# Attention softmax sums: reciprocal over four columns and widening on POOL, and an earlier copy on ScalarE

## The chip, the cores and the metric

The kernel runs on one core of a Trainium2 chip. The metric is device time in microseconds (us) for one execution of the whole program, as the median over runs.

## What is computed

`x` has 8 batches of 1024 nodes with 64 features, `adj` is a 1024 x 1024 mask. Two graph layers follow each other, each with a residual sum and a layer norm. The first (pairs of nodes and hyper-edges) ends about a fifth of the way into the program and the change does not reach it, apart from one semaphore's name. The second is graph attention, with 8 heads whose results are joined, and then an output layer of the same form:

```python
def gat_layer(x, graph, W, b):
    h = x @ W
    s = jnp.einsum('bnd,bmd->bnm', h, h) * graph
    s = jnp.where(s == 0.0, NEG_INF, s)
    a = jax.nn.softmax(s, axis=2)
    return jnp.einsum('bnm,bmd->bnd', a, h) + b
heads = jax.vmap(lambda W, b: gat_layer(flow_x, graph, W, b))(Wh, bh)
cat = jnp.moveaxis(heads, 0, 2).reshape(B, N, H * D)
x = jax.nn.leaky_relu(cat, negative_slope=0.01)
out = gat_layer(x, graph, W_out, b_out)
return jax.nn.leaky_relu(out, negative_slope=0.01)
```

The change concerns the division by the sums of the softmax.

## The kernel before, in words

The attention runs as 72 units, numbered v from 0: 8 batches times 8 heads, then the output layer of 8 batches. A unit has eight tiles t of 128 rows of the 1024 x 1024 scores. The order of work is written out by hand for each engine: every engine has a function `unit(v)` that is a loop over t with its own steps, and semaphores tie the engines together. The units are software-pipelined, so that while unit v computes its scores, unit v-1 is weighed, normalised, projected and copied. Each tile index t of an engine's `unit` is a place in its queue.

**TensorE (PE)** runs, at t: the scores of tile t+2 (`scores`, line 826; two PSUM buffers, so it waits for the mask of the tile before the last), for unit v-1 the weighing of x by the probabilities, and the transposes of tiles 4 to 7 (`turn`, line 839). The weighing has two halves of the columns. The lower half (cc = 0, line 856, in fp16 parts turned by DMA) is done in four parts: two at t = 7 of its own unit, two at t = 0 of the next. The upper half (cc = 1, line 861) follows at t = 1 and t = 3. `make_y` (lines 886, 887) computes the next unit's y in two halves at t = 0 and 2; the second waits for VectorE to have emptied the first. `repeat_inverse` (line 868) at t = 4 transposes the tile `rinv`, which holds the inverse sums widened to 128 x 512, into PSUM. `project` (line 878) at t = 5 multiplies the normalised result by the head's weights.

**VectorE (DVE)** masks the scores and takes the row minimum (`mask`, line 1368), adds a constant to it for tiles 0 to 3 (`shift`, line 1372), copies half of every transposed tile (line 1380), and for unit v-1 adds the two halves of the lower sums (`fold_sum`, line 1395, t = 0), empties the y halves (`take_y`, lines 1412, 1414, t = 1 and 3), multiplies by the widened inverse (`normalise`, line 1402, t = 4) and inverts the sums (`invert`, line 1387): cc = 0, the sums of tiles 0 to 3, at t = 6 of its own unit; cc = 1 at t = 2 of the next. `invert` is one reciprocal over 256 columns whose input is four sums, each read 64 times.

**ScalarE (ACT)** computes the exponentials with their sums (`exp`, line 453), fp16 copies of tiles 0 to 3 (`hi`, line 462), half of every transposed tile (line 470), and takes results out of PSUM: `take_sum(v - 1, 0)` copies the lower rows of the first half (`low_sum`, line 477) once PE has weighed it, and `fold_sum` on VectorE waits for that copy; `take_sum(v - 1, 1)` copies the second half (`osum`, line 481); `take_proj` the projection (lines 488, 490). The exponential of tile 0 waits for `invert(v - 1, 0)` and that of tile 4 for `invert(v - 1, 1)`, since they overwrite the sums that these read. A mask of tile t waits for the exponential of tile t-2, whose input buffer it reuses. In ScalarE's order `take_sum(v - 1, 0)` stands at t = 0, after the exponential of tile 1.

**POOL (GpSimd)** subtracts the fp16 copies of tiles 0 to 3 from the probabilities (`low_part`, line 1619, writes `d_lo`), copies the next weights after the first of these (line 1625), adds the two fp16 parts of x (`sum_parts`, line 1631, writes `xs`), and then runs the leaky relu of unit v-1 (`leaky`, lines 1611 and 1614).

**SP** issues the DMA transposes of `d_hi` and `d_lo` of tiles 0 to 3 in turn (lines 275, 278); PE's first weighing of the unit waits for all eight.

Two kinds of units are longer than the plain ones. In eight units PE also multiplies the joined heads of a finished batch by the output layer's weights (`make_h`, line 897, four parts at t = 0 to 3; the first waits for VectorE's copy of the last transposed tile). In eight units PE also transposes a batch for the output layer (line 934, at t = 3), after VectorE's second `y_lo`. One unit has both.

Of the kernel before, what the change touches and what calls it, by code (L numbers as in the profile page):

```python
# [27 lines left out]
ALU, ACT, AX = mybir.AluOpType, mybir.ActivationFunctionType, mybir.AxisListType  # L28
RMAX = bass.bass_isa.ReduceOp.max

P = 128
B = 8
N = 1024
F = 64
T = N // P
# [3 lines left out]
HEADS = 8  # L39
# [15 lines left out]
def residual_graph_layers(nc, a, out):  # L55
    ctx = ExitStack()
    with ctx:  # L57
        sems = {}

        def s(name):  # L60
            if name not in sems:
                sems[name] = ctx.enter_context(nc.semaphore(name))
            return sems[name]

        def sb(name, shape, dt=FP32, c=ctx):
            return c.enter_context(nc.sbuf_tensor(name, shape, dt))


        ident = sb("ident", [P, P])
# [42 lines left out]
        av_all = sb("av_all", [P, P], c=L0)  # L112
# [58 lines left out]
        d_lo = sb("d_lo", [P, 4, N], FP16)  # L171
        sums = sb("sums", [P, T])
        rinv = sb("rinv", [P, HALF])
        cur_scale = sb("cur_scale", [P, 1])
        osum = sb("osum", [P, HALF])
        onorm = sb("onorm", [P, HALF])
# [112 lines left out]
        def _(act):  # L289
# [148 lines left out]
            def started(v):  # L438
                return not isinstance(v, int) or v > 0
# [16 lines left out]
            def hi(v, t):  # L456

                act.wait_ge(s("probs"), 8 * v + t + 3)
                if t == 0 and started(v):
                    act.wait_ge(s("turned"), 128 * v)  # L460
                act.nop(nofuse=True)
                act.activation(d_hi[:, t, :], probs[:, t, :], ACT.Copy).then_inc(s("d_hi"), 1)  # L462

            def copy(v, t):

                act.wait_ge(s("pT"), 4 * v + t - BY_DMA + 1)
                if t == BY_DMA:
                    act.wait_ge(s("pv"), 8 * v + 8)
                act.nop(nofuse=True)
                act.activation(pt[:, T // 2:T, t % 4 * P:t % 4 * P + P], ps[:, 5, :].rearrange("p (m n) -> p m n", n=P), ACT.Copy).then_inc(s("copied_b"), 1)  # L470

            def take_sum(v, cc):

                act.wait_ge(s("pv"), 8 * v + 4 * cc + 12)
                act.nop(nofuse=True)
                if cc == 0:
                    act.activation(low_sum[F:P, :], ps[F:P, 6, :], ACT.Copy).then_inc(s("osum"), 1)  # L477
                else:
                    act.wait_ge(s("normed"), v + 1)
                    act.nop(nofuse=True)  # L480
                    act.activation(osum[:, QUART:HALF], ps[:, 6, 0:QUART], ACT.Copy).then_inc(s("osum"), 1)

            def take_proj(v, out_unit):
                act.wait_ge(s("projected"), v + 2)
                act.wait_ge(s("cat"), 2 * v + 2)
                act.nop(nofuse=True)
                if out_unit:
                    act.activation(zc[:].rearrange("p c (g n) -> p g c n", g=2), ps[:, 6:8, :].rearrange("p g (c n) -> p g c n", c=2), ACT.Identity, scale=z_scale[:], bias=b_out[:]).then_inc(s("z"), 1)  # L488
                else:
                    act.activation(zc[:].rearrange("p c (g n) -> p g c n", g=2), ps[:, 6:8, :].rearrange("p g (c n) -> p g c n", c=2), ACT.Identity, scale=1.0 / XS, bias=bh[:, bass.ds(v % HEADS, 1)]).then_inc(s("z"), 1)  # L490

            def take_y(v, cc):

                act.wait_ge(s("y"), 2 * v + cc + 1)
                if not isinstance(v, int) or v >= 2:
                    act.wait_ge(s("scores"), 8 * (v - 1) + 1)
                act.nop(nofuse=True)
                act.activation(at(y_hi, v % 2, slice(cc * HALF, cc * HALF + HALF)), ps[:, 7, :], ACT.Copy).then_inc(s("y_hi"), 1)  # L498

            def take_h(q, cc):  # L500

                if cc == 0:
                    act.wait_ge(s("h_made"), 2 * q + 4)
                    act.nop(nofuse=True)
                half = slice(cc * HALF, cc * HALF + HALF)
                high = ax[0:F, q, half] if isinstance(q, int) else ax[0:F, bass.ds(q, 1), half].squeeze(1)
                act.activation(high, ps[cc * F:cc * F + F, 4, :], ACT.Copy, scale=h_inv[cc * F:cc * F + F, :]).then_inc(s("h_hi"), 1)

            def take_back(b):

                act.wait_ge(s("h_t"), b + 1)
                act.activation(x2[:, b], ps[:, 7, :].bitcast(FP16), ACT.Copy).then_inc(s("h_x2"), 1)

            def unit(v, first=False, last=False, out_unit=False, h_batch=None, prev_out=None, next_out=None, back=None):
                prev_out = out_unit if prev_out is None else prev_out
                for t in range(T):
                    if t == 4 and back is not None:
                        take_back(back)
                    if t < BY_DMA:
                        hi(v, t)  # L520
                    if t == 3 and not last:
                        take_y(v + 1, 1)
                    if t == 4 and not first:
                        take_sum(v - 1, 1)
                    if t == 4 and h_batch is not None:
                        take_h(h_batch, 0)
                        take_h(h_batch, 1)
                    if t == 6 and not first:
                        take_proj(v - 1, prev_out)
                    if t < 7:  # L530
                        exp(v, t + 1)
                    elif not last:
                        exp(v + 1, 0)
                    if t == 0 and not first:
                        take_sum(v - 1, 0)
                    if t >= BY_DMA:
                        copy(v, t)

# [17 lines left out]
            with act.Fori(1, HEADS + 1) as v:  # L556
                unit(v)
# [31 lines left out]
        def _(pe):  # L589
# [10 lines left out]
            for q in range(2 * BP):  # L600
# [9 lines left out]
                for i in range(4):  # L610
                    t = (q % 2) * 4 + i
# [114 lines left out]
            pair_scores(1)  # L726
            pe.wait_ge(s("pair_t_out"), 2)
            pe.wait_ge(s("pair_tanh"), 8)
            pe.wait_ge(s("neg_ident"), 1)

            def slots(tag, start, end):
                pe.sem_inc(s(tag + "diff"), 1)
# [130 lines left out]

            def repeat_inverse(v):

                pe.wait_ge(s("rinv"), 2 * v + 4)
                for i in range(4):
                    last = nc.tensor.transpose(ps[:, 7, i * P:i * P + P], rinv[:, i * P:i * P + P], ident[:])  # L868
                last.then_inc(s("rinv_rows"), 1)
# [134 lines left out]
            v = v0 + B - 1  # L1004
# [18 lines left out]
        def _(dve):  # L1023
            v = nc.vector
# [186 lines left out]
                link(v.tensor_tensor(tse[t % 2], se, mask_n[:, t, :].unsqueeze(1).to_broadcast([P, B, E]), ALU.add))  # L1211
                link(v.tensor_reduce(se_max[:, t, :], tse[t % 2], axis=AX.X, op=ALU.max))
            dve.wait_ge(s("se_made"), 1)
            v.tensor_scalar(av_all[:], ident[:], -1.0, None, ALU.mult).then_inc(s("neg_ident"), 1)

            def slots(tag, start, end):

# [164 lines left out]
            def invert(v, cc):  # L1382
                dve.wait_ge(s("probs"), 8 * v + 4 * cc + 6)
                dve.wait_ge(s("rinv_rows"), v + 1)
                where = rinv[:].rearrange("p (c i g f) -> p c g i f", c=2, g=2, f=F)[:, cc]
                total = sums[:, 4 * cc:4 * cc + 4].rearrange("p (g i) -> p g i", g=2)
                nc.vector.reciprocal(where, total.unsqueeze(3).to_broadcast([P, 2, 2, F])).then_inc(s("rinv"), 1)  # L1387

            def fold_sum(v):

# [127 lines left out]

            v = v0 + B - 1
            invert(v, 1)  # L1520
            fold_sum(v)
            add_output(0)
# [19 lines left out]
        def _(pool):  # L1542
            g = nc.gpsimd
# [77 lines left out]
            def next_weights(v):  # L1621

                pool.wait_ge(s("projected"), v + 1)
                pool.nop(nofuse=True)
                g.tensor_copy(w2[:], w_heads[:, bass.ds(v % HEADS, 1), :].squeeze(1)).then_inc(s("w2"), 1)

            def sum_parts(v, b):

                pool.wait_ge(s("pv"), 8 * v + 8)
                pool.nop(nofuse=True)  # L1630
                g.tensor_tensor(xs[:], at(x2, b, slice(None), slice(0, F)), at(x2, b, slice(None), slice(F, P)), ALU.add).then_inc(s("xs"), 1)
# [4 lines left out]
            def unit(v, b, prev=None, weights=False):  # L1636

                for t in range(BY_DMA):
                    low_part(v, t)
                    if t == 0 and weights:  # L1640
                        next_weights(v - 1)
                sum_parts(v, b)
                if prev is not None:
                    back, slot = prev
                    for cc in range(2):
                        pool.wait_ge(s("h_made"), 2 * back + cc + 1)
                        pool.wait_ge(s("cat"), 2 * v + cc)
                        leaky(v - 1, cc, slot)
# [18 lines left out]
            for b in range(1, B):  # L1667
                pool.wait_ge(s("h_x2"), b + 1)
                unit(v0 + b, b, (B, b - 1))


# ---- launch: one core
# [31 lines left out]
```

## Time and profile before

| | us |
|---|---|
| median of 3 runs | 2182.66 (2182.41 to 2184.97) |
| the profiled execution | 2181.25 |
| its span, first to last instruction | 2179.0 |
| busy: PE / DVE / ACT / POOL | 1855.4 / 1768.8 / 1486.8 / 1372.3 |
| share of the span | 85% / 81% / 68% / 63% |
| DVE reciprocals of line 1387, 144 in all | 251.3 |
| mean granted TensorE clock | 0.966 of full |

A group's row gives the line, engine, operation and tiles, the busy time, the mean of one instruction, and the idle time of the engine just before them with what ended it. A timeline row gives start, duration and, in square brackets, the idle time before it and its releaser. Idle time of an engine costs something only where it lies on the ring of waits that sets the period of a unit, so the units are read one at a time.

### The profile page before, as it was taken

What the parts mean: (1) busy time and instruction counts of PE and PEld (TensorE: products, weight loads), DVE (VectorE), ACT (ScalarE), POOL (GpSimd) and SP (SyncE); (2) the same over time, 40 slices, a digit from 0 to 9 for tenths busy, and PEclk for the clock granted to TensorE, in tenths of its full rate; (3) what the DMA queues carried; (4) which work ended last, traced back from release to release, by engine and by line L of the source; (5) the groups of instructions that cost most, each with busy time, mean ns of one, the idle gap of its engine ahead of it and who ended that gap; (6) DMA issues with size and microseconds to landing.
All of it is one profiled execution on the core that took longest, in us unless ns stands there. A gap on an engine that the chain in (4) does not pass through costs nothing. (4 is left out here: it accounts for less than half of the span.)

```text
span 2179.0 us, 40087 instructions
## 1 busy us (share of the span) xinstructions
PE 1855.4 (85%) x10446; PEld 986.2 (45%) x10446; DVE 1768.8 (81%) x2831; ACT 1486.8 (68%) x2262; POOL 1372.3 (63%) x820
## 2 busy tenths in 40 slices
PE   7887666289999999999999999999999999888884
PEld 4443222145445454544545455454544545444442
DVE  4459995788878887887888788788878878887877
ACT  3214444387877886787787678778777877877783
POOL 0118996267766765776676577567667757765662
PEclk9989998599999999999999999999999999999997
DMA  8000000064544454454445445444544544544453
GB/s 214 18 1 0 0 0 2 10 115 78 101 92 78 86 107 77 77 102 91 77 92 101 77 80 105 84 77 92 100 77 82 110 78 78 103 90 78 78 85 70
DMA packets 635431, 166.97 MB, mean 77 GB/s; under 512 B 631921, under 2 KB 633201, under 8 KB 635377
## 3 DMA queue, kind: packets, MB, share of 16 engines
q1 hardware_dynamic: 629824, 165.10, 39.9%
q10 hardware_dynamic: 5552, 1.20, 0.4%
q8 instruction: 28, 0.46, 0.1%
q14 instruction: 27, 0.21, 0.0%
HBM read 13.13 MB, written 2.10 MB: 7 GB/s over the span
## 5 line engine op out<-in xcount | busy, mean ns | idle before, releaser
L1368 DVE CUSTOM_DVE_ANT_0 masked<-ps,adj_mask,cur_scale 128x1024 f32<-128x1024 f32 x576 | 725.6, 1260 | 120.4 <-PE ps L826 113.3
L1619 POOL TENSOR_TENSOR d_lo<-probs,d_hi 128x1024 f16<-128x1024 f32 x288 | 614.9, 2135 | 87.6 <-ACT d_hi L462 71.6
L1611 POOL TENSOR_SCALAR zm<-zc 128x512 f32<-128x512 f32 x142 | 272.5, 1919 | 441.3 <-ACT zc L490 378.4
L453 ACT ACTIVATE probs<-masked,shift 128x1024 f32<-128x1024 f32 x288 | 327.8, 1138 | 153.3 <-DVE rinv L1387 150.8
L453 ACT ACTIVATE probs<-masked,neg_max 128x1024 f32<-128x1024 f32 x288 | 328.8, 1142 | 65.3 <-DVE rinv L1387 64.8
L861 PE MATMUL ps<-pt,xs 128*64 128x256 f32 x2304 | 279.4, 384 | 95.3 <-DVE osum L1395 95.3
L826 PE MATMUL ps<-ax,y_hi 128*128 (+1 forms) x1152 | 347.6, 384 | 1.6 <-ACT ax L544 1.4
L826 PE MATMUL ps<-ax,y_lo 128*128 (+1 forms) x1152 | 344.9, 381 | 0.0
L839 PE MATMUL ps<-ident,probs 128*128 128x128 f32 x2304 | 304.3, 275 | 24.1 <-DVE ax L1421 14.9
L462 ACT ACTIVATE d_hi<-probs 128x1024 f16<-128x1024 f32 x288 | 303.5, 1054 | 15.2
L839 PEld LDWEIGHTS ps<-ident,probs 128*128 128x128 f32 x2304 | 265.0, 142 | 104.3 <-issue 53.9
L861 PEld LDWEIGHTS ps<-pt,xs 128*64 128x64 f32 x2304 | 165.1, 136 | 213.9 <-issue 142.2
L1387 DVE RECIPROCAL rinv<-sums 128x256 f32<-128x256 f32 x144 | 251.3, 1745 | 0.0
L1380 DVE COPY pt<-ps 128x512 f32<-128x512 f32 x288 | 198.5, 689 | 5.7 <-PE ps L839 3.0
L470 ACT ACTIVATE pt<-ps 128x512 f32<-128x512 f32 x288 | 169.3, 588 | 43.5 <-PE ps L839 43.4
L1614 POOL TENSOR_TENSOR cat<-zc,zm 128x512 f32 (+1 forms) x142 | 180.7, 1272 | 23.8 <-POOL zm L1611 21.1
L826 PEld LDWEIGHTS ps<-ax,y_lo 128*128 (+1 forms) x1152 | 113.3, 98 | 137.9 <-issue 3.3
L856 PE MATMUL ps<-pt_hi,x 128*128 128x512 f16 x576 | 171.4, 379 | 0.1
L856 PE MATMUL ps<-pt_lo,x 128*128 128x512 f16 x576 | 171.3, 379 | 0.0
L826 PEld LDWEIGHTS ps<-ax,y_hi 128*128 (+1 forms) x1152 | 96.1, 98 | 143.4 <-issue 97.6
L1395 DVE TENSOR_TENSOR osum<-ps,low_sum 64x256 f32<-64x256 f32 x144 | 60.1, 417 | 98.9 <-ACT low_sum L477 97.9
L1414 DVE TENSOR_TENSOR y_lo<-ps,y_hi 128x512 f32 (+1 forms) x144 | 99.2, 689 | 7.5 <-ACT y_hi L498 0.8
(257 smaller groups left out, 2373.4 us busy)
## 6 DMA issues: line engine op xcount, KB each, us to landing
pt_hi<-d_hi SPq DMA_TRANSPOSE x288, 3.3
pt_lo<-d_lo SPq DMA_TRANSPOSE x288, 3.3
adjT<-in_adjT SPq DMA_DIRECT2D x8, 512.0 KB, 7.2
tmp_d<-in_adj SPq DMA_DIRECT2D x8, 512.0 KB, 3.8
x_nat<-in_x SPq DMA_DIRECT2D x8, 256.0 KB, 7.9
out<-x SPq DMA_DIRECT2D x4, 512.0 KB, 4.5
mask_t<-in_HT SPq DMA_DIRECT2D x2, 256.0 KB, 4.4
w_all<-in_WhT ACTq DMA_DIRECT2D x2, 256.0 KB, 6.4
```

The costliest lines, as they stand in the source:

```text
L453: act.activation(probs[:, t % 4, :], masked[:, t % 2, :], ACT.Exp, scale=-1.0, bias=(shift if t < BY_DMA else neg_max)[:, t % 2:t % 2 + 1] ...
L462: act.activation(d_hi[:, t, :], probs[:, t, :], ACT.Copy).then_inc(s("d_hi"), 1)
L826: last = nc.tensor.matmul(ps[:, 2 * (t % 2) + c, :], at(y, v % 2, slice(t * P, t * P + P)), at(ax, batch_of(v, out_unit), slice(c * HALF, ...
L839: last = nc.tensor.transpose(ps[:, 4 + m // 4, m % 4 * P:m % 4 * P + P], probs[:, t % 4, m * P:m * P + P], ident[:])
L856: last = nc.tensor.matmul(ps[:, 6, :], at(x2, batch_of(v, out_unit), m, slice(0, P)), w[:, m, :], start=(w is pt_hi and m == 0), stop=(w i ...
L861: last = nc.tensor.matmul(ps[g * F:g * F + F, 6, 0:QUART], xs[:, m, :], pt[:, m, g * QUART:g * QUART + QUART], start=(m == 0), stop=(m == ...
L1368: nc.vector.tensor_tensor_reduce(out=masked[:, t % 2, :], in0=ps[:, 2 * (t % 2):2 * (t % 2) + 2, :].rearrange("p a b -> p (a b)"), in1=adj ...
L1380: nc.vector.tensor_copy(pt[:, 0:T // 2, t % 4 * P:t % 4 * P + P], ps[:, 4, :].rearrange("p (m n) -> p m n", n=P)).then_inc(s("copied"), 1)
L1387: nc.vector.reciprocal(where, total.unsqueeze(3).to_broadcast([P, 2, 2, F])).then_inc(s("rinv"), 1)
L1611: g.tensor_scalar(zm[:], zc[:, cc, :], 0.0, -0.99, ALU.min, ALU.mult).then_inc(s("zm"), 1)
L1614: g.tensor_tensor(where, zc[:, cc, :], zm[:], ALU.add).then_inc(s("cat"), 1)
L1619: g.tensor_tensor(d_lo[:, t, :], probs[:, t, :], d_hi[:, t, :], ALU.subtract).then_inc(s("d_lo"), 1)
```

## The change

Three edits. `invert` computes the reciprocal of four sums into a new tile `inverse` of 128 x 8 and signals as before; the exponentials that wait for it are unchanged. POOL's new function `widen` copies these four columns, each 64 times, into `rinv`: cc = 0 after the `d_lo` of tile 1, cc = 1 after the `d_lo` of tile 2, and both for the last unit at the end of POOL's program; `repeat_inverse` on PE waits for POOL instead of VectorE. On ScalarE `take_sum(v - 1, 0)` moves to before the exponential of tile 1, right after `hi` of tile 0. A semaphore is freed by letting the negated identity of the first layer signal `av_all_made`, which it finds at 1, instead of `neg_ident`.

```diff
+        inverse = sb("inverse", [P, T])
...
                     if t < BY_DMA:
                         hi(v, t)
+                    if t == 0 and not first:
+                        take_sum(v - 1, 0)
...
                         exp(v + 1, 0)
-                    if t == 0 and not first:
-                        take_sum(v - 1, 0)
                     if t >= BY_DMA:
...
-            pe.wait_ge(s("neg_ident"), 1)
+            pe.wait_ge(s("av_all_made"), 2)
...
             def repeat_inverse(v):
 
-                pe.wait_ge(s("rinv"), 2 * v + 4)
+                pe.wait_ge(s("wide"), 2 * v + 2)
...
-            v.tensor_scalar(av_all[:], ident[:], -1.0, None, ALU.mult).then_inc(s("neg_ident"), 1)
+            v.tensor_scalar(av_all[:], ident[:], -1.0, None, ALU.mult).then_inc(s("av_all_made"), 1)
...
             def invert(v, cc):
                 dve.wait_ge(s("probs"), 8 * v + 4 * cc + 6)
                 dve.wait_ge(s("rinv_rows"), v + 1)
-                where = rinv[:].rearrange("p (c i g f) -> p c g i f", c=2, g=2, f=F)[:, cc]
-                total = sums[:, 4 * cc:4 * cc + 4].rearrange("p (g i) -> p g i", g=2)
-                nc.vector.reciprocal(where, total.unsqueeze(3).to_broadcast([P, 2, 2, F])).then_inc(s("rinv"), 1)
+                nc.vector.reciprocal(inverse[:, 4 * cc:4 * cc + 4], sums[:, 4 * cc:4 * cc + 4]).then_inc(s("rinv"), 1)
...
+            def widen(v, cc):
+
+                pool.wait_ge(s("rinv"), 2 * v + cc + 3)
+                pool.wait_ge(s("rinv_rows"), v + 1)
+                pool.nop(nofuse=True)
+                where = rinv[:].rearrange("p (c i g f) -> p c g i f", c=2, g=2, f=F)[:, cc]
+                narrow = inverse[:, 4 * cc:4 * cc + 4].rearrange("p (g i) -> p g i", g=2).unsqueeze(3).to_broadcast([P, 2, 2, F])
+                g.tensor_copy(where, narrow).then_inc(s("wide"), 1)
...
                     if t == 0 and weights:
                         next_weights(v - 1)
+                    if t in (1, 2) and prev is not None:
+                        widen(v - 1, t - 1)
...
                 unit(v0 + b, b, (B, b - 1))
+            v = B * HEADS + B - 1
+            widen(v, 0)
+            widen(v, 1)
```

## Rows read from the trace of the kernel before

**Rows 1.** Stretches: length, busy us of each engine; a plain unit, make_h, transposed batch.

```profile
1302.45:1324.97 22.52, 20.74 (x126) 11.36 (x124) 19.73 (x34) 18.10 (x28) 16.21 (x10) 1.00 0.49 93
...
1202.01:1234.76 32.75, 29.63 (x159) 14.27 (x157) 21.85 (x36) 19.59 (x31) 16.27 (x11) 0.95 0.34 64
2044.26:2068.33 24.07, 20.77 (x133) 11.43 (x131) 19.53 (x33) 19.12 (x30) 15.97 (x10) 1.00 0.56 88
```

**Rows 2.** Who waited for whom, 440 to 2120 us: total, times, longest.

```profile
ACT probs L453 <- DVE rinv L1387: 214.0, 134, 2.5
...
PE ps L861 <- DVE osum L1395: 93.1, 62, 1.9
```

**Rows 3.** Timeline of PE, a plain unit: start, duration, instruction, idle time before.

```profile
1302.45 0.59 PE L826 MATMUL ps<-ax,y_hi 128*128 x2
...
1303.31 0.59 PE L856 MATMUL ps<-pt_hi,x 128*128 128x512 f16 x2
...
1307.99 1.95 PE L861 MATMUL ps<-pt,xs 128*64 128x256 f32 x16 [1.50 <-DVE osum L1395]
...
1311.19 0.39 PE L886 MATMUL ps<-ax,g_hi 128*128 x1 [0.28 <-DVE y_lo L1414]
...
1314.91 0.59 PE L826 MATMUL ps<-ax,y_lo 128*128 x2
1315.51 1.09 PE L839 MATMUL ps<-ident,probs 128*128 128x128 f32 x8
1316.43 0.60 PE L868 MATMUL ps<-ident,rinv 128*128 128x128 f32 x4
...
1324.97 0.59 PE L826 MATMUL ps<-ax,y_hi 128*128 x2
```

**Rows 4.** Timeline of DVE, the same unit: the mask of tile 3.

```profile
1307.78 1.28 DVE L1368 CUSTOM_DVE_ANT_0 masked<-ps,adj_mask,cur_scale 128x1024 f32<-128x1024 f32 x1
```

**Rows 5.** Timeline of ACT, the same unit: exponential of tile 1, copy of lower rows.

```profile
1305.02 1.14 ACT L453 ACTIVATE probs<-masked,shift 128x1024 f32<-128x1024 f32 x1
...
1306.28 0.59 ACT L477 ACTIVATE low_sum<-ps 64x512 f32<-64x512 f32 x1
```

**Rows 6.** Lines 1387 and 1508: count, duration ns min/median/max, first and last start.

```profile
L1387 DVE RECIPROCAL rinv<-sums x144: 1741/1746/1750, 449.8 to 2138.5; 128x256 f32<-128x256 f32 x144
...
L1508 DVE RECIPROCAL ln_var<-ln_var x2: 349/351/353, 2165.3 to 2170.7; 128x32 f32<-128x32 f32 x2
```

**Rows 7.** Timeline of PE, a unit with make_h: its first part, the lower weighing.

```profile
1204.06 1.94 PE L897 MATMUL ps<-cat,w_out 128*64 128x512 f32 x8 [1.02 <-DVE pt L1380]
1205.93 0.60 PE L856 MATMUL ps<-pt_hi,x 128*128 128x512 f16 x2
```

**Rows 8.** Timeline of ACT, the same unit: the copy of the lower rows.

```profile
1207.92 0.59 ACT L477 ACTIVATE low_sum<-ps 64x512 f32<-64x512 f32 x1 [2.11 <-PE ps L856]
1208.54 1.06 ACT L462 ACTIVATE d_hi<-probs 128x1024 f16<-128x1024 f32 x1
```

**Rows 9.** Timeline, last unit: exponential of tile 4, mask of tile 6.

```profile
2127.99 1.15 ACT L453 ACTIVATE probs<-masked,neg_max 128x1024 f32<-128x1024 f32 x1 [1.51 <-DVE rinv L1387]
...
2129.36 1.28 DVE L1368 CUSTOM_DVE_ANT_0 masked<-ps,adj_mask,cur_scale 128x1024 f32<-128x1024 f32 x1 [0.43 <-issue]
```

**Rows 10.** Lines of POOL: count, duration ns min/median/max, first and last start.

```profile
L1625 POOL COPY w<-w_heads x63: 283/293/311, 479.5 to 1946.0; 128x128 f32 x55, 128x128 f32<-128x128 f32 x8
...
L1611 POOL TENSOR_SCALAR zm<-zc x142: 1917/1918/1977, 470.7 to 2138.6; 128x512 f32<-128x512 f32 x142
...
L1619 POOL TENSOR_TENSOR d_lo<-probs,d_hi x288: 2119/2135/2157, 435.2 to 2126.6; 128x1024 f16<-128x1024 f32 x144
```

**Rows 11.** Timeline of POOL, the plain unit: d_lo of tiles 1 to 3.

```profile
1308.11 6.61 POOL L1619 TENSOR_TENSOR d_lo<-probs,d_hi 128x1024 f16<-128x1024 f32 x3
```

**Rows 12.** Timeline of SP, the plain unit: the last transpose issued.

```profile
1316.36 1.28 SPq L278 DMA_TRANSPOSE pt_lo<-d_lo  x1
```

**Rows 13.** Timeline of PE, an output unit: the transposed batch.

```profile
2057.36 0.62 PE L934 MATMUL ps<-ident,ax 128*128 128x128 f16 x8 [1.80 <-DVE y_lo L1414]
```

## Prediction

> **What bounds the kernel now.** I read the stretch view first, cut to one repetition of the attention loop, from one start of TensorE's score matmuls for tile 2 to the next. A plain unit takes 22.52 us, and no engine fills it: PE is busy 20.74, VectorE 19.73, ScalarE 18.10, POOL 16.21 [rows 1]. So the unit is a ring of waits, and the chain of waits that ended last, which covers only the end of the span, says nothing of it. Next comes the view of who waited for whom: ScalarE's exponentials stand 214.0 us for VectorE's reciprocals, and the weighing matmuls of the upper half stand 93.1 us for VectorE's fold of the sums [rows 2]. Third, the timelines of one unit. I count from S, the start of the scores of tile 2 (1302.45). PE starts weighing the lower half at S+0.86, waits 1.50 and starts the upper half at S+5.54, starts the second half of the next y at S+8.74 after waiting 0.28, and is back at S after 22.52 [rows 3]. VectorE masks tile 3 at S+5.33 [rows 4]. ScalarE starts tile 1's exponential at S+2.57 and the copy of the lower rows of the sums (low_sum) at S+3.83 [rows 5].
>
> The ring reads: reciprocal, exponential of tile 0, d_hi, exponential of tile 1, low_sum, fold, mask of tile 3, the two y operations, the matmuls of the next y, then PE's own order to the next unit's scores, their mask, a copy, the reciprocal. The change touches this ring twice.
>
> **The reciprocal.** One of 256 columns takes 1.746 us, one of 32 takes 0.351 [rows 6]: a line through both gives 6.2 ns a column and 0.15 us fixed, so four columns are an estimated 0.18 us. The bounds are 0.15 and 0.35, the row of 32. Taken: 0.18, which is nearer the small row. Removed are 1.57 us twice a unit, 226 us of VectorE in 144 calls. That is not the gain: VectorE has 2.8 us idle in a unit already.
>
> **What is late instead.** Tile 0's exponential no longer waits for the reciprocal, so ScalarE reaches the moved copy early and stands there until PE has weighed the lower half; that wait is new. Behind it in ScalarE's order stand tile 1's exponential and all later ones; VectorE's mask of tile 3 waits for that exponential, because it reuses the score buffer. Where today low_sum did wait for PE, it started 1.99 us after the weighing began (1205.93 to 1207.92) [rows 7, 8]. So low_sum starts at S+0.86+1.99 = S+2.85. The next ScalarE instruction came 0.62 later [rows 8], so tile 1's exponential starts at S+3.47, 0.90 later than today. From an exponential's start to the mask that it releases is 1.37 (2127.99 to 2129.36) [rows 9]: mask of tile 3 at S+4.84, against S+5.33. From that mask to the y matmuls is 3.41 today (1307.78 to 1311.19) [rows 3, 4]: S+8.25. This is 0.49 earlier.
>
> The other branch is no later: from low_sum to the upper weighing is 1.71 (1306.28 to 1307.99) [rows 3, 5], hence S+4.56, then 1.95 for it and 0.86 for scores, S+7.37, before S+8.25. After the y matmuls PE takes 13.78 to the next S. In it, the last scores pair before tile 4's transposes takes 0.60 instead of 0.43 (1314.91 to 1315.51, against 0.86 for two pairs) [rows 3]: PE stands 0.17 for tile 4's exponential, which itself stood for the second reciprocal. That stand goes. **A plain unit: 0.49 + 0.17 = 0.66 saved**, 21.86 us.
>
> Bounds per plain unit. At least 0.3, if the 0.17 stays and the chain to the y matmuls costs 0.2 more. At most 1.15: if the exponential did not hold the mask, it would follow the fold, 1.50 after low_sum (1306.28 to 1307.78) [rows 4, 5], at S+4.35, which saves 0.98, plus 0.17. This end shows that the two edits pull against each other: with the short reciprocal, low_sum could run at about S+2.85 anyway, and ahead of tile 1's exponential it only delays the latter. I take 0.66, since ScalarE runs in order and the wait is certain.
>
> **POOL's widening.** It adds two copies to 256 columns each. A copy of 128 columns takes 0.293; twice that is 0.59. Bounds: 0.29 (no growth) and 0.96 (half of a 512-column operation of 1.918) [rows 10]. Taken: 0.59, as the row of the same operation, so 1.2 a unit, which POOL's 6.3 idle us hold. The first stands between d_lo of tiles 1 and 2, the second between 2 and 3; behind them stand the later d_lo, xs and the leaky steps. Two covers matter. The d_lo of tiles 1 to 3 end at 1308.11+6.61 = 1314.72 and would end at 1315.9; SP, which takes its eight transposes in turn, issues the last one at 1316.36 [rows 11, 12]. Cover: 0.46; past it the next unit's weighing would be late. And PE's transposes of the widened tile start at 1316.43, 0.66 earlier then, 1315.77; the widened tile is ready at 1308.11 + 2·2.2 (a third of the 6.61 each) + 2·0.59 = 1313.7, if the second reciprocal, which VectorE runs right after the mask of tile 4, has ended by 1313.1; else POOL stands, with the d_lo of tile 3 behind it. Cover: 2.1. I put the widening at nothing on the path.
>
> The Trainium skill speaks against such a move: its page Perfetto Trace Analysis, section Optimizing Scalar/DVE Operations, says that GpSimd and VectorE share an SBUF read port, so that moving work between them might not help. The rows disagree so far: 288 d_lo operations of POOL took 2.119 to 2.157 us whatever VectorE did beside them, and 144 reciprocals 1.741 to 1.750 [rows 6, 10].
>
> **Other units.** Of 71 units from the second on, 56 are plain. Eight carry the output layer's input matmuls; seven of these alone (32.75 us, [rows 1]) start them after PE stood 1.02 for a copy that VectorE makes behind reciprocal and mask [rows 7]. Most of that goes, since only PE's own transposes hold the copy then: 0.93 taken, bounds 0.5 and 1.02. Eight transpose a batch back; seven of these alone (24.07 us, [rows 1]) stand 1.80 for y_lo, which stands behind the second reciprocal [rows 13]: between 0.66 and 0.66+1.57, taken 1.2, as ScalarE's y_hi feeds the same step. The one with both: 1.5. The first unit and the tail: 0, give or take 2, since POOL's last two copies run while PE still weighs. The renamed semaphore costs nothing, as the same instruction signals.
>
> **Sum.** 56·0.66 + 7·0.93 + 7·1.2 + 1.5 = 37.0 + 6.5 + 8.4 + 1.5 = 53.4. The profiled execution took 2181.25 us (span 2179.0), 1.4 under the median of 2182.66: 2127.8 for it, **2129** for the median. By the bounds: 56·1.15 + 16.4 = 81 gives 2102; 56·0.3 + 3.5 + 4.6 + 0.7 = 26 gives 2157.
>
> **Rivals.**
> - PE becomes the bound. If both of its waits went, a plain unit would be 22.52 - 1.50 - 0.28 - 0.17 = 20.57 [rows 3], 56·1.95 + 16 = 125 saved: 2057. For it: PE is the busiest. Against it: the moved copy waits for PE in every unit. Chance of 2057 to 2102: 0.12.
> - A smaller gain, 2157 to 2178, if the chain through tile 1's exponential loses 0.3 to 0.6 more than the rows show: 0.09.
> - No gain, 2178 to 2187: the new ScalarE wait takes the place of the old one whole (tile 1's exponential at S+4.1). For it: ScalarE is moved from one wait to another. Or one widening blocks VectorE for its 0.59 on the chain, which leaves 0.07 a unit. The latter is what the skill's sentence on the shared port would mean. Together 0.10, of it 0.03 for the port.
> - Slower: the widening reads four columns 64 times each, and no row shows such a read. At w us each, the tile is ready at 1312.5 + 2w; past w = 1.63 PE waits for it at 1315.77, and from w = 1.96 the unit is longer than today, by 2 us for each us. At 2.5 it would be 71·(2·0.87 - 0.66) = 77 more: 2259. Against it: 2.5 us is 9.8 ns a column, and the slowest of POOL's rows is 3.7 (1.918 over 512) [rows 10]. Chance 0.07.
>
> My forecast, 2102 to 2157, has 0.62. The range takes most of the smaller gain and part of the larger: 2080 to 2170. A difference of 0.2% (4.4 us) is about what can be told from none. Faster by more: 0.62 + 0.12 + 0.09 = 0.83; within: 0.09; slower: 0.08 (the slow widening, and 0.01 of the no-gain case).
>
> **What would show it.** Right: reciprocals at 0.18; the exponentials' waits for them gone; low_sum with about 1 us of idle time before it in plain units, put down to PE's weighing; plain units near 21.9; y matmuls preceded by a wait of about 0.9 for y_lo; POOL's copies near 0.6 and nobody waiting for them. Wrong: no idle time ahead of low_sum, a widening past 1.6 us, or a wait of PE for the widened tile.

## The result and the profile after

The changed kernel takes 2128.89 us, the median of four runs (2127.21 to 2130.18), against 2182.66 (2182.41 to 2184.97) for the kernel before: a ratio of 0.9751, 95% interval 0.9734 to 0.9768. The profiled execution took 2130.18 us, with a span of 2128.3; it is the slowest of the four. Most line numbers are off by one from those of before: scores L827, lower weighing L857, upper weighing L862, mask L1369, fold L1394.

The page, the busy times and the chain that ended last:

```profile
PE 1853.9 (87%) x10439; PEld 985.8 (46%) x10446; DVE 1567.0 (74%) x2831; ACT 1499.5 (70%) x2262; POOL 1416.8 (67%) x964
...
PE 64%; DVE 12%; issue 9%; ACT 6%; POOL 4%; SPq 1%; DMA 1%; DVEq 1%; ACTq 0%; POOLq 0%
```

VectorE's busy time fell by 201.8 us and POOL's rose by 44.5. The stretch view over one plain unit, one with make_h and one with a transposed batch (this stretch starts 1.18 us ahead of the unit's S), with the columns of [rows 1]:

```profile
1302.31:1324.30 21.99, 20.70 (x127) 11.35 (x125) 16.99 (x33) 18.29 (x28) 16.85 (x12) 1.00 0.51 95
1184.43:1214.55 30.12, 27.95 (x159) 13.24 (x156) 18.66 (x35) 19.81 (x30) 16.88 (x13) 1.00 0.37 70
2020.00:2042.79 22.79, 20.81 (x132) 11.45 (x130) 16.80 (x33) 19.23 (x30) 16.59 (x12) 1.00 0.54 93
```

A plain unit is 0.53 us shorter than in [rows 1], one with make_h 2.63 (0.95 between units at the full granted clock, see below), one with a batch 1.28. VectorE lost 2.74 us of work in a plain unit, and the unit got 0.53 of it. The two instructions that carry the change, by line (count, duration in ns min/median/max, first and last start):

```profile
L1633 POOL COPY rinv<-inverse x144: 386/396/411, 463.4 to 2091.2; 128x256 f32<-128x256 f32 x144
...
L1386 DVE RECIPROCAL inverse<-sums x144: 166/169/176, 453.2 to 2087.9; 128x4 f32<-128x4 f32 x144
```

Who waited for whom from 440 to 2080 us (total, times, longest), against [rows 2]:

```profile
ACT low_sum L478 <- PE ps L857: 89.4, 71, 3.2
...
PE ps L887 <- DVE y_lo L1413: 41.7, 56, 2.2
ACT probs L454 <- DVE inverse L1386: 41.3, 71, 1.0
...
PE ps L862 <- DVE osum L1394: 33.1, 63, 0.8
```

The exponentials' wait for reciprocals fell from 214.0 to 41.3 us and PE's wait for the fold from 93.1 to 33.1. The prediction's sign was that the exponentials' waits would be gone; 41.3 us are left, as ScalarE still stands 0.53 ahead of tile 0's exponential in most units. That costs a plain unit nothing, since ScalarE stands 1.05 behind it, ahead of low_sum. In their place stand ScalarE's wait for PE ahead of low_sum and PE's wait for y_lo. Nobody waits for the widened tile: POOL's line is in no row of this view. One plain unit, S = 1302.31, PE first (start, duration, instruction, idle time before):

```profile
1302.31 0.59 PE L827 MATMUL ps<-ax,y_hi 128*128 x2
...
1306.88 1.95 PE L862 MATMUL ps<-pt,xs 128*64 128x256 f32 x16 [0.52 <-DVE osum L1394]
...
1310.56 0.39 PE L887 MATMUL ps<-ax,g_hi 128*128 x1 [0.76 <-DVE y_lo L1413]
...
1313.84 0.61 PE L827 MATMUL ps<-ax,y_hi 128*128 x2
...
1314.71 1.04 PE L840 MATMUL ps<-ident,probs 128*128 128x128 f32 x8
1315.58 0.60 PE L869 MATMUL ps<-ident,rinv 128*128 128x128 f32 x4
...
1316.45 0.59 PE L827 MATMUL ps<-ax,y_lo 128*128 x2
1317.00 1.09 PE L840 MATMUL ps<-ident,probs 128*128 128x128 f32 x8
```

VectorE in the same unit: the mask of tile 3, the mask of tile 6, the copy of tile 4.

```profile
1307.14 1.28 DVE L1369 CUSTOM_DVE_ANT_0 masked<-ps,adj_mask,cur_scale 128x1024 f32<-128x1024 f32 x1 [0.51 <-ACT probs L454]
...
1315.05 1.28 DVE L1369 CUSTOM_DVE_ANT_0 masked<-ps,adj_mask,cur_scale 128x1024 f32<-128x1024 f32 x1 [0.85 <-PE ps L827]
...
1316.26 0.68 DVE L1381 COPY pt<-ps 128x512 f32<-128x512 f32 x1
```

ScalarE, the moved copy and tile 1's exponential:

```profile
1305.16 0.59 ACT L478 ACTIVATE low_sum<-ps 64x512 f32<-64x512 f32 x1 [1.05 <-PE ps L857]
1305.78 1.15 ACT L454 ACTIVATE probs<-masked,shift 128x1024 f32<-128x1024 f32 x1
```

POOL, the two copies that widen:

```profile
1310.32 0.40 POOL L1633 COPY rinv<-inverse 128x256 f32<-128x256 f32 x1
1310.68 2.14 POOL L1618 TENSOR_TENSOR d_lo<-probs,d_hi 128x1024 f16<-128x1024 f32 x1
1312.76 0.40 POOL L1633 COPY rinv<-inverse 128x256 f32<-128x256 f32 x1
```

PE in a unit with a batch, S = 2021.18, the transposed batch:

```profile
2033.00 0.62 PE L935 MATMUL ps<-ident,ax 128*128 128x128 f16 x8 [0.94 <-DVE y_lo L1413]
```

The chain to the next y is as forecast: low_sum at S+2.85, tile 1's exponential at S+3.47, mask of tile 3 at S+4.83, upper weighing at S+4.57, y matmuls at S+8.25. ScalarE stands 1.05 us ahead of low_sum, and VectorE then stands 0.51 for the exponential that the copy delays. Behind the y matmuls the unit takes 13.74 us, not the 13.61 that the prediction counted on.

### The profile page after: what moved, and what is told of

Its sections match the earlier page's. It is cut to its first block, busy times and chain, and to the rows that moved or that the text cites. A ratio compares the mean times of both kernels' runs of the same rounds, so it can differ in the third digit from the quotient of the medians.

```text
span 2128.3 us, 40492 instructions
## 1 busy us (share of the span) xinstructions
PE 1853.9 (87%) x10439; PEld 985.8 (46%) x10446; DVE 1567.0 (74%) x2831; ACT 1499.5 (70%) x2262; POOL 1416.8 (67%) x964
## 4 chain that ended last, share of the span: by engine, by line
PE 64%; DVE 12%; issue 9%; ACT 6%; POOL 4%; SPq 1%; DMA 1%; DVEq 1%; ACTq 0%; POOLq 0%
PE ps L827 18%; PE ps L840 12%; PE ps L857 12%; PE ps L862 6%; ACT probs L454 5%; DVE masked L1369 4%; PE ps L879 4%; PE ps L898 3%; PE ps L639 2%; POOL adjT L1573 2%; DVE y_lo L1413 2%; DVE y_hi L1411 2%; POOL tmp_d L1569 2%; PE ps L869 2%; PE ps L887 1%
## 5 line engine op out<-in xcount | busy, mean ns | idle before, releaser
L1369 DVE CUSTOM_DVE_ANT_0 masked<-ps,adj_mask,cur_scale 128x1024 f32<-128x1024 f32 x576 | 736.2, 1278 | 249.1 <-PE ps L827 200.5
L1618 POOL TENSOR_TENSOR d_lo<-probs,d_hi 128x1024 f16<-128x1024 f32 x288 | 615.2, 2136 | 93.0 <-ACT d_hi L463 93.0
L454 ACT ACTIVATE probs<-masked,shift 128x1024 f32<-128x1024 f32 x288 | 328.6, 1141 | 44.2 <-DVE inverse L1386 41.3
L827 PE MATMUL ps<-ax,y_hi 128*128 (+1 forms) x1152 | 348.6, 384 | 1.1 <-ACT ax L545 1.1
L827 PE MATMUL ps<-ax,y_lo 128*128 (+1 forms) x1152 | 345.4, 382 | 0.0
L862 PE MATMUL ps<-pt,xs 128*64 128x256 f32 x2304 | 279.4, 384 | 33.6 <-DVE osum L1394 33.6
L862 PEld LDWEIGHTS ps<-pt,xs 128*64 128x64 f32 x2304 | 165.1, 136 | 152.2 <-issue 89.1
L827 PEld LDWEIGHTS ps<-ax,y_lo 128*128 (+1 forms) x1152 | 113.5, 99 | 138.6 <-issue 4.4
L857 PE MATMUL ps<-pt_hi,x 128*128 128x512 f16 x576 | 171.4, 379 | 0.4 <-DMA pt_lo<-d_lo 0.4
L857 PE MATMUL ps<-pt_lo,x 128*128 128x512 f16 x576 | 171.3, 379 | 0.0
L827 PEld LDWEIGHTS ps<-ax,y_hi 128*128 (+1 forms) x1152 | 96.2, 98 | 143.6 <-issue 90.5
L1394 DVE TENSOR_TENSOR osum<-ps,low_sum 64x256 f32<-64x256 f32 x144 | 60.1, 417 | 72.3 <-ACT low_sum L478 71.3
L478 ACT ACTIVATE low_sum<-ps 64x512 f32<-64x512 f32 x72 | 42.6, 592 | 90.6 <-PE ps L857 90.6
```

The costliest lines, as they stand in the source:

```text
L454: act.activation(probs[:, t % 4, :], masked[:, t % 2, :], ACT.Exp, scale=-1.0, bias=(shift if t < BY_DMA else neg_max)[:, t % 2:t % 2 + 1] ...
L827: last = nc.tensor.matmul(ps[:, 2 * (t % 2) + c, :], at(y, v % 2, slice(t * P, t * P + P)), at(ax, batch_of(v, out_unit), slice(c * HALF, ...
L857: last = nc.tensor.matmul(ps[:, 6, :], at(x2, batch_of(v, out_unit), m, slice(0, P)), w[:, m, :], start=(w is pt_hi and m == 0), stop=(w i ...
L862: last = nc.tensor.matmul(ps[g * F:g * F + F, 6, 0:QUART], xs[:, m, :], pt[:, m, g * QUART:g * QUART + QUART], start=(m == 0), stop=(m == ...
L1369: nc.vector.tensor_tensor_reduce(out=masked[:, t % 2, :], in0=ps[:, 2 * (t % 2):2 * (t % 2) + 2, :].rearrange("p a b -> p (a b)"), in1=adj ...
L1618: g.tensor_tensor(d_lo[:, t, :], probs[:, t, :], d_hi[:, t, :], ALU.subtract).then_inc(s("d_lo"), 1)
```

## The experiments

The theory that I tested (A): three in-order queues make the ring, so the two edits overlap and even work against each other; each alone would gain by another route; the widening is hidden. Its rivals said that the move carries the gain, that the widening or the second reciprocal does, or that one more edit of order opens the next bound. Runs of one batch share a chip; the kernel before took 2184.14 us there for the first four (median of seven), 2183.46 for the last four.

### The reciprocal and the widening without the move

```diff
                     if t < BY_DMA:
                         hi(v, t)
-                    if t == 0 and not first:
-                        take_sum(v - 1, 0)
...
                     elif not last:
                         exp(v + 1, 0)
+                    if t == 0 and not first:
+                        take_sum(v - 1, 0)
```

> The changed kernel with ScalarE's copy of the lower rows back behind tile 1's exponential. Theory A (the narrow reciprocals give the gain, the move costs): low_sum still starts near S+2.85, because PE's weighing releases it, the mask of tile 3 then follows the fold at about S+4.35 instead of waiting for the exponential (S+4.83 in the changed kernel), and the next y matmuls start 0.47 earlier. Plain units 21.5 us instead of 21.99, total 2095 to 2103 us. Rival B (the move is a part of the gain): tile 1's exponential holds the copy back, low_sum starts near S+3.8 as before the change, plain units stay at 22.0 to 22.5, total 2130 to 2170 us.

Measured: 2102.13 us (2099.91 to 2103.9), ratio 0.9629 (0.9609 to 0.9649). This kernel, with less changed, is 26.8 us faster than the changed one. PE in a plain unit with S = 1312.81 and length 21.61:

```profile
1317.51 1.95 PE L862 MATMUL ps<-pt,xs 128*64 128x256 f32 x16 [0.65 <-DVE osum L1394]
...
1320.68 0.39 PE L887 MATMUL ps<-ax,g_hi 128*128 x1 [0.26 <-DVE y_lo L1413]
```

ScalarE in it:

```profile
1314.51 1.14 ACT L454 ACTIVATE probs<-masked,shift 128x1024 f32<-128x1024 f32 x1
...
1315.77 0.59 ACT L478 ACTIVATE low_sum<-ps 64x512 f32<-64x512 f32 x1
```

Tile 1's exponential starts at S+1.70 in place of S+3.47, and low_sum still starts at S+2.96, only 0.11 later than when it was moved ahead. The y matmuls start at S+7.87, 0.38 earlier than in the changed kernel. From the second unit's S to that of the 72nd the two profiled executions differ by 27.6 us: 20.7 in the 55 plain units, 7.1 in the seven with a batch (21.77 against 22.79), and on balance next to nothing in those with make_h (30.15 and 30.12 at the full clock). So the move costs what the delayed exponential holds up, as A has it.

### The move without the narrow reciprocal

```diff
                     if t < BY_DMA:
                         hi(v, t)
+                    if t == 0 and not first:
+                        take_sum(v - 1, 0)
...
                     elif not last:
                         exp(v + 1, 0)
-                    if t == 0 and not first:
-                        take_sum(v - 1, 0)
```

> The kernel before with only ScalarE's copy moved; the reciprocals stay at 256 columns on VectorE. Theory A: the copy no longer waits for tile 1's exponential, which the reciprocal delays, so low_sum starts near S+2.85 instead of S+3.83, the mask of tile 3 waits for the exponential at S+4.84 instead of S+5.33. The move alone then saves about 0.5 us a unit, total 2140 to 2155 us: each part alone saves, and together less than the sum. Rival B2 (the move only ever delays the exponential, so alone it costs): plain units 22.5 to 23.1, total 2183 to 2225 us.

Measured: 2142.08 us (2139.96 to 2144.81), ratio 0.9814 (0.9793 to 0.9835). ScalarE in a plain unit with S = 1306.57:

```profile
1306.57 1.15 ACT L453 ACTIVATE probs<-masked,shift 128x1024 f32<-128x1024 f32 x1 [2.10 <-DVE rinv L1387]
...
1309.42 0.59 ACT L477 ACTIVATE low_sum<-ps 64x512 f32<-64x512 f32 x1 [0.18 <-PE ps L856]
1310.03 1.15 ACT L453 ACTIVATE probs<-masked,shift 128x1024 f32<-128x1024 f32 x1
```

The wait of 2.10 us for the wide reciprocal is all there, yet low_sum starts at S+2.85 and tile 1's exponential at S+3.46, the same as in the changed kernel; the unit is 21.99 long, the same again. Once the copy stands ahead of the exponential, PE's weighing sets the time, and what the narrow reciprocal frees is spent ahead of low_sum (0.18 us of idle time becomes 1.05). What the reciprocals still bring, 13.2 us, comes for the most part from the other units: of the 12.0 us between the two unit starts in the profiled executions, 6.8 are in the units with make_h, 3.5 in those with a batch, 0.7 in the one with both and 1.0 in the plain ones. Those with a batch are 23.29 here and 22.79 in the changed kernel. In those with make_h PE still stands as in [rows 7], for a unit whose S is 1187.74:

```profile
1189.78 1.94 PE L897 MATMUL ps<-cat,w_out 128*64 128x512 f32 x8 [1.02 <-DVE pt L1380]
```

This is S+2.04; in the changed kernel these matmuls start at S+1.10. At the full clock such a unit takes 31.07 before and with the move alone, 30.15 with the reciprocals alone and 30.12 with both, so its gain is that of the reciprocals.

Together, saved against the kernel before: reciprocals alone 82 us, move alone 42, both 54.

### POOL's copies, twice and six times

```diff
-                pe.wait_ge(s("wide"), 2 * v + 2)
+                pe.wait_ge(s("wide"), n * (2 * v + 2))
...
-                g.tensor_copy(where, narrow).then_inc(s("wide"), 1)
+                for i in range(n):
+                    if i:
+                        pool.wait_ge(s("wide"), n * (2 * v + cc) + i)
+                        pool.nop(nofuse=True)
+                    g.tensor_copy(where, narrow).then_inc(s("wide"), 1)
```

With n = 2:

> The changed kernel, but POOL writes each half of the widened tile twice, the second write after the first has signalled (about 0.95 us instead of 0.40). Theory A (POOL's work is covered): the ring through repeat_inverse, project, the leaky steps and d_lo is 19.1 us + 2w, which with w = 0.95 is 21.0, below 21.99, so no change within 0.2%, 2125 to 2133 us. Rival C (GpSimd's copies hold VectorE up on the shared port, or delay the transposes): up to 1.1 us a unit more, 2150 to 2210 us.

Measured: 2128.75 us (2127.44 to 2129.2), ratio 0.9754 (0.9736 to 0.9772), plain units of 21.99: no difference from the changed kernel, with 0.93 us a half instead of 0.40. With n = 6:

> The changed kernel, but POOL writes each half of the widened tile six times in a chain (w about 0.40 + 5 times 0.55 = 3.15 us). Theory A: now the ring of 19.1 + 2w sets the unit: 25.4 us, and PE waits for the widened tile before it transposes it; total about 2130 + 70 times 3.4 = 2370 us (2330 to 2410). Rival D (the transposes by DMA give way first, or nothing waits): under 2250 us, and no wait of PE for POOL's copy.

Measured: 2385.88 us in one run. POOL in one unit, and then who waited:

```profile
1311.28 3.07 POOL L1637 COPY rinv<-inverse 128x256 f32<-128x256 f32 x6
```

```profile
PEld ps L869 <- POOL rinv L1637: 164.3, 53, 3.4
PE ps L869 <- POOL rinv L1637: 154.9, 54, 3.1
```

At 3.07 us a half, the prediction's slow-widening rival gives 0.66 - 2·(3.07 - 1.63) = -2.22, a unit of 24.7; the units at the full granted clock are about 24.9. Others are about 26.5, with matmuls at the lower granted clock behind PE's wait. So the cover is real. If a unit grows by 2 us for each us past it, as that rival has it, it ends near 1.6 us a half, where the prediction put it; at 0.40 us the copies lie far inside.

### The next bound: VectorE's half of y ahead of the mask of tile 3

Without the move, VectorE does the fold, then the mask of tile 3, then the first half of the next y, for which PE waits. This run puts the half of y ahead of the mask, on top of the first experiment:

```diff
                 for t in range(T):
...
+                    if t == 1 and not last:
+                        take_y(v + 1, 0)
                     if t < 6:
                         mask(v, t + 2)
...
-                    if t == 1 and not last:
-                        take_y(v + 1, 0)
```

> The kernel of the first experiment (copy behind tile 1's exponential), and VectorE empties the first half of the next y ahead of the mask of tile 3. There PE stood 0.65 for the fold and 0.26 for y_lo in a plain unit. Theory A: the 0.26 goes, but the mask of tile 3 ends near S+7.5, and through tiles 3 and 4's exponentials the transposes of tile 4 come at about S+12.0, where they stand already; so plain units stay at 21.5 to 21.65, total 2095 to 2103 us. Rival E (y_lo is all that holds PE): 0.26 a unit less, total 2080 to 2088 us.

Measured: 2087.41 us (2086.47 to 2089.64), ratio 0.9562 (0.9546 to 0.9578). Theory A, which expected ScalarE's chain through the delayed mask to eat the gain, was wrong here; the total is in rival E's range. PE in a plain unit, S = 1299.89, length 21.20:

```profile
1307.34 0.38 PE L887 MATMUL ps<-ax,g_hi 128*128 x1
...
1311.62 1.09 PE L840 MATMUL ps<-ident,probs 128*128 128x128 f32 x8
```

PE's wait ahead of the y matmuls (S+7.45) is gone, and tile 4's transposes start at S+11.73. A had put these transposes some 0.3 us too late. The plain unit shown gained 0.41, more than E's 0.26: from the start of the last scores pair to the y matmuls PE takes 0.43 here and took 0.85 in the first experiment, so that the wait cost 0.42, and the idle time in the row understates it. E's total came out in part by luck: the units with a batch got 0.37 longer (22.14 against 21.77), and four units with make_h ran at the lower granted clock in the profiled execution, against one.

The same edit on top of the changed kernel, with the move in place:

> The changed kernel (copy ahead of tile 1's exponential) with VectorE's y ahead of the mask of tile 3. PE's wait of 0.76 for y_lo should go. Theory A: tile 1's exponential still starts at S+3.47, and ScalarE's own chain then gives tile 4's exponential at about S+10.9 and its transposes at S+12.3 against 12.4, so little comes of it: 2116 to 2128 us, and it stays behind the kernel with the copy left in its place (2102). Rival F (the moved copy costs only by way of the mask of tile 3 and y): total 2085 to 2100 us, as good as with the copy left in its place.

Measured: 2125.09 us (2122.85 to 2127.64), ratio 0.9737 (0.9721 to 0.9753); units of 21.76. PE, S = 1295.25:

```profile
1307.55 1.09 PE L840 MATMUL ps<-ident,probs 128*128 128x128 f32 x8 [0.67 <-ACT probs L454]
```

Here the wait ahead of y goes too, but tile 4's transposes wait for the exponential until S+12.30. All ScalarE work behind the moved copy is late: tile 4's exponential starts at S+10.94 (1306.19) against S+10.37 (1310.26) in the run above. This is as A has it. The move thus holds the unit on a second branch as well, and the two kernels of this pair differ by 37.7 us. Against the changed kernel the plain units of the profiled execution gain 10.6 us in all, of which 5.1 go again in units that ran at the lower granted clock.

### Only the first reciprocal narrow

```diff
                 dve.wait_ge(s("rinv_rows"), v + 1)
-                nc.vector.reciprocal(inverse[:, 4 * cc:4 * cc + 4], sums[:, 4 * cc:4 * cc + 4]).then_inc(s("rinv"), 1)
+                if cc == 0:
+                    nc.vector.reciprocal(inverse[:, 0:4], sums[:, 0:4]).then_inc(s("rinv"), 1)
+                else:
+                    where = rinv[:].rearrange("p (c i g f) -> p c g i f", c=2, g=2, f=F)[:, cc]
+                    total = sums[:, 4 * cc:4 * cc + 4].rearrange("p (g i) -> p g i", g=2)
+                    nc.vector.reciprocal(where, total.unsqueeze(3).to_broadcast([P, 2, 2, F])).then_inc(s("rinv"), 1)
...
-                    if t in (1, 2) and prev is not None:
-                        widen(v - 1, t - 1)
+                    if t == 1 and prev is not None:
+                        widen(v - 1, 0)
```

PE's wait ahead of the transposes of the widened tile is split between the two semaphores accordingly.

> The changed kernel, but the second reciprocal of a unit (tiles 4 to 7) stays on VectorE over 256 columns; only the first is narrow and widened by POOL. Theory A: the first lies on the ring, the second only feeds tile 4's exponential and stands ahead of y_lo in units that transpose a batch. So plain units lose 0.1 to 0.2 (back to about 22.1), the seven units with a transposed batch lose about 1.2, total 2137 to 2149 us. Rival G (both reciprocals count alike): half of the gain goes, about 2155 us or more.

Measured: 2134.89 us (2132.7 to 2136.49), ratio 0.978 (0.9764 to 0.9797). Below what either theory gave. VectorE in a plain unit, y matmuls at 1308.53:

```profile
1309.50 1.75 DVE L1392 RECIPROCAL rinv<-sums 128x256 f32<-128x256 f32 x1
...
1313.02 1.28 DVE L1370 CUSTOM_DVE_ANT_0 masked<-ps,adj_mask,cur_scale 128x1024 f32<-128x1024 f32 x1
1314.23 0.69 DVE L1382 COPY pt<-ps 128x512 f32<-128x512 f32 x1
```

The mask of tile 6 starts 4.49 us after the y matmuls (1313.02 - 1308.53). In the changed kernel it is 4.49 too (1315.05 - 1310.56), where VectorE stood 0.85 for PE's scores of tile 6, which start 3.28 behind y (1313.84). The wide reciprocal fills just that gap: the unit stays 21.99, and A's loss of 0.1 to 0.2 in it was wrong. Only units with a batch lose, 23.29 against 22.79, 3.5 us in seven. By the medians the second reciprocal is worth some 6 us of the 54, which the two intervals hardly tell apart (0.9764 to 0.9797 here, 0.9734 to 0.9768 for the changed kernel); the trace shows the 3.5.

### The upper weighing later

On top of the best kernel so far, PE's first upper weighing goes behind the scores of tile 4, so that it has no wait for the fold:

```diff
-                        for cc, part in (((0, 2), (0, 3)), ((1, 0), (1, 1)), (), ((1, 2), (1, 3)))[t]:
+                        for cc, part in (((0, 2), (0, 3)), (), ((1, 0), (1, 1)), ((1, 2), (1, 3)))[t]:
```

> As the fifth (copy left in its place, y ahead of the mask of tile 3), and PE computes the scores of tile 4 ahead of the upper half's first weighing, so that the fold has 0.86 us more. Theory A: PE's waits for the fold and for y_lo go, but the transposes of tile 4 wait for their exponential at about S+12.0, so the total stays at 2090 to 2103 us. Rival E: both waits are won, 0.9 a unit, total 2035 to 2050 us.

Measured: 2087.36 us (2085.56 to 2089.02), ratio 0.9557 (0.9541 to 0.9573), a little under A's range; units of 21.20 as without it. PE, S = 1301.09:

```profile
1312.83 1.09 PE L840 MATMUL ps<-ident,probs 128*128 128x128 f32 x8 [0.55 <-ACT probs L454]
```

The wait for the fold (0.65) is gone, and PE stands 0.55 for tile 4's exponential, again until S+11.74. In this arrangement ScalarE's chain to tile 4 is the bound, as A has it. The run without this edit had its transposes at S+11.73, 0.57 after the last scores pair in place of 0.43, so it had already come up against the same bound.

## Why the forecast came out as it did

The forecast of 2129 us and the measured 2128.89 agree more closely than their terms do. From the start of the second unit's S to that of the 72nd, the changed kernel took 1611.33 us against 1664.41: 53.1 saved. By kinds of unit:

| kind of unit | forecast, us | saved, us |
|---|---|---|
| plain | 56·0.66 = 37.0 | 33.1 (55 intervals, 0.60 on average, 0.53 in the one of the rows) |
| with make_h, 7 | 6.5 | 10.1 |
| with a batch, 7 | 8.4 | 9.1 |
| with both, 1 | 1.5 | 0.7 |
| all | 53.4 | 53.1 |

The agreement is luck in part: the plain units fell 3.9 us short, and those with make_h came out 3.6 over, nearly all of it by the granted clock (below).

- **The chain up to the y matmuls.** All five times came within 0.01 us of the forecast. That this is a chain and not a coincidence is shown by the first two experiments: with the copy back in its place the exponential starts at S+1.70 and y at S+7.87; with the copy moved alone the times are those of the changed kernel.
- **The stand of 0.17 ahead of tile 4's transposes** is the term that was mis-sized in a plain unit. It went: from the y matmuls to these transposes it is now 4.15 us, 4.32 in [rows 3]. But the transposes of tile 5 now stand: 0.55 us after the last scores pair instead of 0.43, because they wait for VectorE's copy of tile 4, which ends at 1316.26 + 0.68 = 1316.94. And the group behind the stand takes 1.09 instead of 1.04. Of the 0.17, 0.04 was left at the next S (13.78 to 13.74). The prediction asked what is late next for the exponential, and not for the copy behind the mask of tile 6. That mask is held by PE's own scores at y + 3.28, however short the reciprocal; the seventh run shows this.
- **The units with make_h.** The start of their matmuls came 0.95 earlier (S+1.10, S+2.05 before), as forecast: 0.93 each. The other 3.5 us came from something that the prediction did not have. In six of these units PE stands 2.09 to 2.16 us ahead of tile 4's transposes and in the seventh 1.76, in both kernels; behind it PE ran at the lower granted clock in four of the seven units before and in two after, at about 1.7 us each. Other executions have other counts: one of seven with the copies doubled. So these 3.5 us are no effect of the change that I can show.
- **Batch units.** 1.28 each in most, 1.2 forecast. The y matmuls come 0.43 earlier, PE stands 0.94 for y_lo instead of 1.80 [rows 13], and y_lo itself now waits 0.38 for ScalarE's y_hi, as the prediction had it. **The unit with both** was taken too high: before, it stood 0.70 for the copy ahead of make_h and not at all ahead of the transposed batch, and it saved 0.71.
- **The widening** took 0.40 us, not 0.59, and is hidden, as forecast; doubling it changed nothing and six copies opened the wait. The Trainium skill's page Perfetto Trace Analysis, section Optimizing Scalar/DVE Operations, says that GpSimd and VectorE share an SBUF read port, so that an offload between them might not help. No such cost shows here: POOL's 288 d_lo operations have a mean of 2136 ns with the copies and 2135 without, and 126 masks that ran beside a widening copy took 1.279 us on average, as did 82 that ran beside an idle POOL. With the narrow reciprocals and the widening alone the kernel is 82 us faster.
- **The first unit and the tail** were given 2 us either way: in the profiled execution the second unit's S came 3.4 us later, with a granted clock of 0.67 from 400 to 460 us against 0.76, and the tail was 1.0 us shorter. Together that is 2.4 us lost, a little more than the 2 given; the profiled executions so differ by 51.1 us, and the medians by 53.8.
- **"The two edits pull against each other"** stood in the prediction as the reading of its upper end (1.15 a unit). It is shown: without the move the plain unit saves 0.91. The mask of tile 3 there starts at S+4.46 and not S+4.35, and 0.13 of the 0.17 do not come.

The rivals fall as follows. PE did not become the bound: it stands 0.52 for the fold and 0.76 for y_lo in a plain unit. (That rival's 20.57 took the idle times of the rows, 1.50 and 0.28; from start to start the two waits cost 1.66 and 0.45, which makes 20.24.) No widening blocked VectorE, by the masks above. The new wait did take the place of the old, but not whole.

What stays open is why PE falls to the lower granted clock in some make_h units and not in others.

## What to carry to other kernels

Try two edits of one ring apart as well as together: here 82 and 42 us alone made 54 together, and the smaller change was the faster kernel. Moving an operation ahead in an in-order queue is free only while its input is there; when another edit makes the queue reach it early, all that stands behind it waits along. For each wait that goes, follow the unit on to the next instruction that was on time by less than the wait was long; here that was a copy whose reader, the transposes of tile 5, starts 2.3 us later. Price a wait from start to start, with it and without: an idle time of 0.26 in a row cost 0.42. The best order found keeps the copy behind the exponential and takes y ahead of the mask (weighing later adds nothing to it): 2087.41 us, 0.9562 of the kernel before (0.9546 to 0.9578).

## What the runs showed of the hardware

A POOL copy to 256 columns that reads each of four columns 64 times takes 0.40 us, against 0.293 for a plain copy to 128 [rows 10]: by the two, 0.8 ns for each further column, so the repeated read is not slow. A VectorE reciprocal of four columns takes 0.17 us, close to the 0.18 of the line through 32 and 256 columns [rows 6]. TensorE's clock after the same stand of 2.10 us differs between units: the stretch view from the transposes on, in the kernel before and then in the changed one (granted clock in the third column from the end):

```profile
1223.61:1227.00 3.39, 3.39 (x15) 2.58 (x16) 2.48 (x4) 1.69 (x4) 0.00 (x0) 0.57 0.00 0
```

```profile
1205.09:1208.50 3.41, 3.41 (x26) 2.81 (x28) 3.23 (x5) 1.80 (x5) 0.00 (x0) 1.00 0.00 0
```

PE was busy throughout both, with 15 instructions at a granted clock of 0.57, close to the lower level (1.2 of 2.4 GHz), and 26 at the full one.
